# Leaky relu in one ScalarE pass on SBUF, without a matmul seed, and with the loops written out, in a two-layer graph network kernel

## The chip, the cores and the metric

One core of a Trainium2 chip. The metric is device time in microseconds (us) for one execution. PE is the matmul engine (TensorE), ACT is ScalarE, DVE is VectorE, POOL is GpSimd, SP is the queue that issues nearly all DMAs.

## What is computed

x is 2048 x 256, adj 2048 x 2048. The first layer is graph attention with 4 heads of 256 features, the second a mean over neighbours.

```python
def _L0_gnn_ref(h, adj_mat, W, a):
    ht = (h @ W).reshape(N, N_HEADS, N_HIDDEN).transpose(1, 0, 2)
    src = jnp.einsum('hnd,hd->hn', ht, a_src)
    dst = jnp.einsum('hnd,hd->hn', ht, a_dst)
    e = jax.nn.leaky_relu(src[:, :, None] + dst[:, None, :], SLOPE) + adj_mat[None]
    att = jax.nn.softmax(e, axis=-1)
    h_prime = jnp.einsum('hij,hjd->hid', att, ht)
    return h_prime.mean(axis=0)

def _L1_gnn_ref(input_features, adj, W, b):
    A = (adj != 0).astype(input_features.dtype)
    hidden = input_features @ W + b
    deg = jnp.sum(A, axis=0)
    return A @ hidden / deg[:, None]

h = jnp.maximum(_layernorm(x, axis=-1), 0.0)
x = x + _L0_gnn_ref(h, adj, L0_gnn_W, L0_gnn_a)
h = jnp.maximum(_layernorm(x, axis=-1), 0.0)
x = x + _L1_gnn_ref(h, adj, L1_gnn_W, L1_gnn_b)
```

## The kernel before

Every engine has a program of its own, in an order written by hand; semaphores tie them. There are three stages.

**Start (0 to about 84 us).** x is normalized, h and W are transposed and split into fp16 high and low parts, `weigh(g)` (L805) makes h W in 32 groups, ACT writes its high half (`hw_high`, L562) and DVE its low half (`hw_low`, L1068). The rows src and dst of the four heads are found; `D` (`dst_rows`) holds dst of each head on all partitions, `src` (`src_bias`) one column for each unit. Units 0 to 4 of the attention are already interleaved here.

**Attention (about 84 to 500 us).** A block is 128 rows of the adjacency (`ib`, 16 of them), a unit one head of a block (`u = 4 ib + h`, 64 of them). Leaky relu is built as 0.01 (s + d) + relu(0.99 (s + d)), all scaled by the slope ahead of time. Unit u passes through:

- `relu_term` (L569), ACT: relu((1 - slope)/slope (src + dst)) into the PSUM tensor `R` (`ps_relu`, four of the eight banks, one buffer for all units). It waits for the logits of unit u-1, the last reader of R.
- `seed` (L826), PE: four matmuls of 12 rows x 512 that add the linear part of dst to R. Unit u+4's seed stands in the middle of the 16 high matmuls of unit u (`multiply`, L836).
- `logits` (L1076), DVE: R plus the adjacency row (`ADJ`), negated, into `E[:, h]` on SBUF for heads 0 to 2 and into `ADJ` itself for head 3, with the row's minimum. It waits for the seed and, for heads 0 to 2, for `probs_lo` of unit u-4, the last reader of E.
- `exp` (L585), ACT, in place, with the row's sum; `row_inverse` (L1099), DVE.
- `high` (L593), ACT: the probabilities' fp16 high half `PA`; `low` (L1091), DVE: the low half `PB`.
- `transpose_hi`, `transpose_lo` (L326, L334), SP: DMA transposes to `TA`, `TB`, each with two buffers.
- `multiply`, `multiply_low` (L836, L849), PE: 16 matmuls of 512 columns and 16 of 256 for each unit, summed over the block's heads in PSUM.

In slot u the engines are at different units. ACT's order is high(u+2), relu(u+5), exp(u+4). DVE's is logits(u+4), row_inverse(u+3), low(u+2). SP's is transpose_hi(u+2), transpose_lo(u+2). PE's is multiply(u) with seed(u+4) in it, multiply_low(u). Once in a block there are besides: on DVE `x1_sum`, `x1_stats` (h = 0), `hidden` (h = 1), `norm1`, `mask_rows` (h = 2) and `count_rows` (h = 3); on ACT `h1_relu`; on PE `transpose_h1` and `hidden`; on SP the load of x for the residual, two stores, and the load of the adjacency block two blocks ahead (1 MB, after transpose_lo in h = 1).

**Aggregation (about 500 us to the end).** The mask columns, cast by ACT, times the hidden rows on PE; `out_half`, `half_x1`, `finish` and `store` bring out the rows.

`block_loop` (L261) writes out the first four blocks and the last two (on DVE the last four) and runs the others in a hardware loop; the aggregation has such loops too. In a looped block the addresses come from registers, and an increment of a semaphore that nobody reads (`passed_...`) stands behind many waits.

## Time and profile before

| | |
|---|---|
| time, median of 3 runs | 575.63 us (573.85 to 581.57) |
| profiled execution, first to last instruction | 574.3 us |
| PE busy | 516.8 us (90%) |
| ACT busy | 455.0 us (79%) |
| DVE busy | 427.4 us (74%) |
| POOL busy | 31.5 us (5%) |
| mean granted TensorE clock | 0.984 |

The profiled execution's span is within the range of the timed runs and 1.3 us under their median. Busy shares are means over three stages that use the engines differently, so they are to be read stage by stage. A row of the timeline gives start, duration, engine, line, operation, tiles, and in brackets the idle time of the engine before it and what ended it. Starts of consecutive instructions lie closer together than their durations, as they overlap by about 0.1 us.

### The profile page before, as it was taken

Reading aid. Unit: us, or ns where it says so; the run is one execution under the profiler, and the core shown is the slowest. Engines: PE = TensorE matmul, PEld = TensorE weight load, DVE = VectorE, ACT = ScalarE, POOL = GpSimd, SP = SyncE. Lnnn points to the kernel's source line nnn. Section 1 sums busy time; section 2 is a strip of 40 time slices with the busy share of each in tenths; the row PEclk is TensorE's granted clock in tenths of the full one; section 3 lists DMA queues with packets and bytes.
Section 4 is the critical chain, followed back from the end, with each engine's and each line's share of the span. In section 5 each row is a group of like instructions: output and inputs, shape, how many; then the busy total and the mean of one; then the engine's idle time right before and its main releaser. Section 6 shows DMA issues by size and latency. Waiting matters only on the chain.

```text
span 574.3 us, 8931 instructions
## 1 busy us (share of the span) xinstructions
PE 516.8 (90%) x3008; PEld 306.6 (53%) x3008; DVE 427.4 (74%) x571; ACT 455.0 (79%) x380; POOL 31.5 (5%) x65
## 2 busy tenths in 40 slices
PE   7997889998989979798989998898989897988896
PEld 6743335544545545454545555454645554666785
DVE  6577868898979797888889898998989896221111
ACT  3476977999879797989998988999999985445570
POOL 3100000000000000000000000000000000002121
PEclk8899999999989999999999999999999999989999
DMA  8026437999999999999999999999999999958511
GB/s 311 11 94 275 88 60 136 232 201 228 210 195 235 179 233 187 216 205 229 201 229 214 222 223 203 234 212 226 205 232 218 212 217 206 195 163 220 128 57 37
DMA packets 300281, 108.78 MB, mean 189 GB/s; under 512 B 284736, under 2 KB 295376, under 8 KB 297696
## 3 DMA queue, kind: packets, MB, share of 16 engines
q1 hardware_dynamic: 300224, 108.45, 88.4%
q8 instruction: 14, 0.23, 0.2%
q14 instruction: 11, 0.09, 0.0%
q10 hardware_dynamic: 32, 0.01, 0.0%
HBM read 30.81 MB, written 6.32 MB: 65 GB/s over the span
## 4 chain that ended last, share of the span: by engine, by line
SPq 25%; ACT 18%; issue 15%; PE 15%; DMA 13%; DVE 13%; DVEq 0%; ACTq 0%; POOLq 0%
SPq L332 13%; SPq L340 7%; ACT logits L590 6%; PE ps_relu L911 6%; ACT probs_hi L598 5%; DMA probs_hi_t<-probs_hi 5%; DVE probs_lo L1096 5%; DMA x<-in_x 3%; PE ps_q L845 3%; ACT ps_relu L582 3%; SPq L349 2%; PE ps_q L821 2%; DVE logits L1087 1%; DMA mask_t<-mask_t 1%; PE ps_relu L744 1%
## 5 line engine op out<-in xcount | busy, mean ns | idle before, releaser
L845 PE MATMUL ps_q<-h_w_split,probs_hi_t 128*128 128x512 f16 x1024 | 244.9, 383 | 31.0 <-DMA probs_hi_t<-probs_hi 29.5
L845 PEld LDWEIGHTS ps_q<-h_w_split,probs_hi_t 128*128 128x128 f16 x1024 | 94.5, 98 | 143.4 <-issue 27.6
L582 ACT ACTIVATE ps_relu<-dst_rows,src_bias 128x2048 f32<-128x2048 f32 x63 | 123.9, 1967 | 42.5 <-DVE small L1087 42.3
L1087 DVE CUSTOM_DVE_ANT_0 logits<-ps_relu,adj_rows 128x2048 f32<-128x2048 f32 x48 | 109.9, 2289 | 21.4 <-PE ps_relu L831 19.9
L854 PE MATMUL ps_q<-h_w_split,probs_lo_t 128*128 128x256 f16 x1024 | 122.2, 273 | 0.6 <-DMA probs_lo_t<-probs_lo 0.6
L1096 DVE SCALAR_TENSOR_TENSOR probs_lo<-logits,small,probs_hi 128x2048 f16<-128x2048 f32 x48 | 112.7, 2348 | 8.7 <-ACT probs_hi L598 8.7
L854 PEld LDWEIGHTS ps_q<-h_w_split,probs_lo_t 128*128 128x128 f16 x1024 | 100.1, 98 | 24.6 <-DMA probs_lo_t<-probs_lo 1.1
L590 ACT ACTIVATE logits<-logits,small 128x2048 f32<-128x2048 f32 x48 | 95.4, 1989 | 0.0
L598 ACT ACTIVATE probs_hi<-logits,small 128x2048 f16<-128x2048 f32 x48 | 95.4, 1988 | 0.0
L911 PE MATMUL ps_relu<-hidden_split,mask_columns 128*128 128x512 f32 x240 | 58.1, 400 | 5.8 <-ACT mask_columns L644 4.3
L911 PEld LDWEIGHTS ps_relu<-hidden_split,mask_columns 128*128 128x128 f32 x240 | 45.6, 192 | 16.3 <-ACT mask_columns L644 3.0
L821 PE MATMUL ps_q<-w_split,h_split 128*128 128x512 f16 x192 | 43.8, 380 | 6.6 <-DVE h_w_split L1071 6.6
L1230 DVE SCALAR_TENSOR_TENSOR out_rows<-ps_relu,rdeg,out_half_x 128x256 f32<-128x256 f32 x16 | 7.7, 484 | 43.2 <-POOL out_half_x L483 29.8
L1087 DVE CUSTOM_DVE_ANT_0 adj_rows<-ps_relu,adj_rows 128x2048 f32<-128x2048 f32 x16 | 36.6, 2291 | 2.4 <-DVE mask_t L991 2.2
L1096 DVE SCALAR_TENSOR_TENSOR probs_lo<-adj_rows,small,probs_hi 128x2048 f16<-128x2048 f32 x16 | 37.5, 2344 | 0.1
L821 PEld LDWEIGHTS ps_q<-w_split,h_split 128*128 128x128 f16 x192 | 17.8, 98 | 31.1 <-DVE h_w_split L1071 8.8
L598 ACT ACTIVATE probs_hi<-adj_rows,small 128x2048 f16<-128x2048 f32 x16 | 31.8, 1988 | 2.6 <-DMA probs_hi_t<-probs_hi 2.6
L644 ACT ACTIVATE mask_columns<-mask_t 128x1024 fp32r (+1 forms) x26 | 26.3, 1053 | 8.5 <-DMA mask_t<-mask_t 8.2
L590 ACT ACTIVATE adj_rows<-adj_rows,small 128x2048 f32<-128x2048 f32 x16 | 31.9, 1993 | 0.4 <-DVE small L1087 0.4
L465 POOL TENSOR_SCALAR small<-small 128x1 f32<-128x1 f32 x16 | 3.6, 224 | 468.1 <-DVE small L1129 468.1
L831 PE MATMUL ps_relu<-dst_pieces,pick_rows 12*128 12x512 bf16 x256 | 25.3, 386 | 3.8 <-ACT ps_relu L582 3.2
L1071 DVE SCALAR_TENSOR_TENSOR h_w_split<-ps_q,h_w_split 128x512 f16<-128x512 f32 x32 | 21.3, 685 | 9.6 <-ACT h_w_split L565 9.6
(106 smaller groups left out, 334.6 us busy)
## 6 DMA issues: line engine op xcount, KB each, us to landing
adj_rows<-in_adj SPq DMA_DIRECT2D x16, 1024.0 KB, 6.4
dst_rows<-dst_scratch SPq DMA_DIRECT2D x4, 1024.0 KB, 5.9
x_all<-in_x SPq DMA_DIRECT2D x4, 512.0 KB, 6.9
x<-in_x SPq DMA_DIRECT2D x16, 128.0 KB, 2.6
x_scratch<-x SPq DMA_DIRECT2D x16, 128.0 KB, 1.8
out<-out_rows SPq DMA_DIRECT2D x16, 128.0 KB, 1.7
hidden_scratch<-hidden SPq DMA_DIRECT2D x15, 128.0 KB, 2.2
hidden_in<-hidden_scratch SPq DMA_DIRECT2D x2, 768.0 KB, 5.4
```

Of the source, the lines that this page charges most:

```text
L332: sp.dma_start_transpose(TA[:, e, :, :], PA[:, e, :]).then_inc(hi_in[e], 16)
L340: sp.dma_start_transpose(TB[:, e, :, :], PB[:, e, :]).then_inc(lo_in[e], 16)
L582: nc.scalar.activation(R[:, :], rows, ACT.Relu, scale=(1.0 - SLOPE) / SLOPE, bias=src[:, bass.ds(u, 1)]).then_inc(relu_ready, 1)
L590: nc.scalar.activation(rows, rows, ACT.Exp, scale=-1.0, bias=nmax[:, h:h + 1], accum_out=rsum[:, h:h + 1]).then_inc(probs_ready, 1)
L598: nc.scalar.activation(PA[:, h % 2, :], logits_of(h, parity), ACT.Copy, scale=rinv[:, h:h + 1])\
L644: last = nc.scalar.activation(mask_of(q, j)[:, :, half * P // 2:(half + 1) * P // 2].rearrange("p (c s) m -> p c s m", s=2), rows, ACT.Copy)
L821: last = nc.tensor.matmul(PW[g % 4][:, :], HS[:, left, k, b * P:(b + 1) * P], WS[:, right, k, c], start=(i == 0), stop=(i == 5))
L845: last = nc.tensor.matmul(ACC[parity][:, :], TA[:, e, b, :], H[:, h, b, :], start=(h == 0 and b == 0), stop=False)
L854: last = nc.tensor.matmul(ACC[parity][:, F:2 * F], TB[:, e, b, :], H[:, h, b, 0:F], start=False, stop=(h == HEADS - 1 and b == NB - 1))
L911: last = nc.tensor.matmul(AC[j], mask_of(q, j)[:, b, :], HO[:, b, :], start=(b == 0), stop=(b == NB - 1))
L1087: nc.vector.tensor_tensor_reduce(out=logits_of(h, parity), in0=R[:, :], in1=ADJ[:, parity, :], scale=-1.0, scalar=3.0e38, op0=ALU.add, op1 ...
L1096: nc.vector.scalar_tensor_tensor(PB[:, h % 2, :], logits_of(h, parity), rinv[:, h:h + 1], PA[:, h % 2, :], ALU.mult, ALU.subtract).then_in ...
```

## The change

Leaky relu is one ACTIVATE with its own function (`Prelu`, alpha = slope). For heads 0 to 2 its result goes into `E[:, h]` on SBUF, and DVE adds the adjacency there in place; for head 3 it goes into R. The matmul seeds are gone. The waits move: ACT's leaky relu waits for `probs_lo` of unit u-4 (heads 0 to 2) or for the logits of unit u-4 (head 3), and no longer for the logits of u-1; DVE's logits wait for the leaky relu alone. The scales that the old form needed are dropped from `src` and `WAX`. All hardware loops are written out, on all engines, with the `passed_...` increments taken away.

```diff
@@ leaky relu, ACT @@
-            def relu_term(u, h):
+            def leaky_term(u, h):
 
                 rows = D[:, h, :]
-                if isinstance(u, int) and u == 0:
+                if u == 0:
                     act.wait_ge(src_ready, 1)
                     act.wait_ge(dst0_spread, 1)
                     rows = R[:, :]
-                else:
-                    act.wait_ge(logits_ready, u)
-                if isinstance(u, int) and 1 <= u <= HEADS:
+                if 1 <= u <= HEADS:
                     act.wait_ge(dst_in[h], 16)
-                if not isinstance(u, int):
-                    act.sem_inc(passed_act, 1)
-                nc.scalar.activation(R[:, :], rows, ACT.Relu, scale=(1.0 - SLOPE) / SLOPE,
-                                     bias=src[:, bass.ds(u, 1)]).then_inc(relu_ready, 1)
+                if past(u, HEADS):
+                    if h < HEADS - 1:
+                        act.wait_ge(probs_lo_ready, u - HEADS + 1)
+                    else:
+                        act.wait_ge(logits_ready, u - HEADS + 1)
+                nc.scalar.activation(leaky_of(h), rows, ACT.Prelu, bias=src[:, u:u + 1],
+                                     alpha=SLOPE).then_inc(leaky_ready, 1)
...
+        def leaky_of(h):
+
+            return E[:, h, :] if h < HEADS - 1 else R[:, :]
@@ seeds, PE @@
-            def seed(u, h):
-
-                pe.wait_ge(relu_ready, u + 1)
-                for c in range(4):
-                    rows = slice(32 * c, 32 * c + 3 * HEADS)
-                    last = nc.tensor.matmul(R[:, BANK * c:BANK * (c + 1)],
-                                            SEL[rows, h:h + 1].to_broadcast([3 * HEADS, P]), DP[rows, :],
-                                            start=False, stop=True, skip_group_check=True)
-                last.then_inc(seeded, 1)
...
                 for b in range(NB):
-                    if b == NB // 2 and has(u + 4):
-                        seed(u + 4, h)
                     last = nc.tensor.matmul(ACC[parity][:, :], TA[:, e, b, :], H[:, h, b, :],
                                             start=(h == 0 and b == 0), stop=False)
...
-                if g % 5 == 0 and 1 <= g // 5 <= 4:
-                    seed(g // 5 - 1, g // 5 - 1)
@@ logits, DVE @@
-                if past(u, HEADS) and h < 3:
-                    vec.wait_ge(probs_lo_ready, u - HEADS + 1)
-                vec.wait_ge(seeded, u + 1)
-                if not isinstance(u, int):
-                    vec.sem_inc(passed_vec, 1)
-                nc.vector.tensor_tensor_reduce(out=logits_of(h, parity), in0=R[:, :], in1=ADJ[:, parity, :],
+                vec.wait_ge(leaky_ready, u + 1)
+                nc.vector.tensor_tensor_reduce(out=logits_of(h, parity), in0=leaky_of(h), in1=ADJ[:, parity, :],
                                                scale=-1.0, scalar=3.0e38, op0=ALU.add, op1=ALU.min,
                                                accum_out=nmax[:, h:h + 1]).then_inc(logits_ready, 1)
@@ scales @@
-                last = nc.vector.tensor_scalar(WAX[:, :, c, 32 * c:32 * c + 4 * HEADS],
-                                               WAP.rearrange("p k q h -> p k (q h)"), SLOPE, None, ALU.mult)
+                last = nc.vector.tensor_copy(WAX[:, :, c, 32 * c:32 * c + 4 * HEADS],
+                                             WAP.rearrange("p k q h -> p k (q h)"))
...
-                ACT.Copy, scale=(1.0 - SLOPE) / SLOPE).then_inc(src_ready, 1)
+                ACT.Copy).then_inc(src_ready, 1)
@@ loops: SP, ACT and PE; DVE alike with last=4 @@
             def body(ib, parity):
                 for h in range(HEADS):
                     slot(ib, h, parity)
-            block_loop(pe, body)
+            for ib in range(NB):
+                body(ib, ib % 2)
@@ loops of the aggregation, on PE; the other engines alike @@
-            with pe.Fori(2, NB // BUFS) as quad:
+            for quad in range(2, NB // BUFS):
                 for j in range(BUFS):
                     aggregate(BUFS * quad + j, j)
```

## Rows read from the trace of the kernel before

**Rows 1.** Page part 1, engines over the span: busy us (share) xinstructions.

```profile
PE 516.8 (90%) x3008; PEld 306.6 (53%) x3008; DVE 427.4 (74%) x571; ACT 455.0 (79%) x380; POOL 31.5 (5%) x65
```

**Rows 2.** Busy time by stage: window, us, engines, PEclk, DMA share, GB/s.

```profile
40.00:84.00 44.00, 36.35 (x168) 14.62 (x168) 35.27 (x48) 33.84 (x42) 0.00 (x0) 1.00 0.50 144
...
261.00:442.00 181.00, 168.22 (x1057) 95.14 (x1055) 162.25 (x197) 165.98 (x120) 5.58 (x14) 1.00 1.05 219
```

**Rows 3.** Timeline, ACT, first and last relu of the looped part: start, us, what.

```profile
89.13 1.97 ACT L582 ACTIVATE ps_relu<-dst_rows,src_bias 128x2048 f32<-128x2048 f32 x1 [3.64 <-DVE small L1087]
...
466.47 1.95 ACT L582 ACTIVATE ps_relu<-dst_rows,src_bias 128x2048 f32<-128x2048 f32 x1
```

**Rows 4.** Timeline, one unit from relu to relu on ACT, PE and DVE.

```profile
306.85 1.97 ACT L582 ACTIVATE ps_relu<-dst_rows,src_bias 128x2048 f32<-128x2048 f32 x1 [1.45 <-DVE small L1087]
...
308.75 1.99 ACT L590 ACTIVATE logits<-logits,small 128x2048 f32<-128x2048 f32 x1
...
308.87 0.40 PE L831 MATMUL ps_relu<-dst_pieces,pick_rows 12*128 12x512 bf16 x4 [0.27 <-ACT ps_relu L582]
...
309.52 2.28 DVE L1087 CUSTOM_DVE_ANT_0 logits<-ps_relu,adj_rows 128x2048 f32<-128x2048 f32 x1
...
312.63 1.95 ACT L582 ACTIVATE ps_relu<-dst_rows,src_bias 128x2048 f32<-128x2048 f32 x1
```

**Rows 5.** Timeline, DVE in one block: its logits at both ends, its waits.

```profile
304.35 2.29 DVE L1087 CUSTOM_DVE_ANT_0 logits<-ps_relu,adj_rows 128x2048 f32<-128x2048 f32 x1 [0.16 <-issue]
...
312.86 2.35 DVE L1096 SCALAR_TENSOR_TENSOR probs_lo<-logits,small,probs_hi 128x2048 f16<-128x2048 f32 x1 [0.68 <-ACT probs_hi L598]
...
325.81 0.48 DVE L1114 SCALAR_TENSOR_TENSOR x<-ps_q,small,x 128x256 f32<-128x256 f32 x1 [0.49 <-DMA x<-in_x]
...
330.01 2.29 DVE L1087 CUSTOM_DVE_ANT_0 logits<-ps_relu,adj_rows 128x2048 f32<-128x2048 f32 x1 [0.16 <-issue]
```

**Rows 6.** Groups by line and form: xcount | busy us, mean ns | idle before.

```profile
L582 ACT ACTIVATE ps_relu<-dst_rows,src_bias 128x2048 f32<-128x2048 f32 x63 | 123.9, 1967 | 42.5 <-DVE small L1087 42.3
...
L1087 DVE CUSTOM_DVE_ANT_0 logits<-ps_relu,adj_rows 128x2048 f32<-128x2048 f32 x48 | 109.9, 2289 | 21.4 <-PE ps_relu L831 19.9 <-issue 1.3
...
L831 PE MATMUL ps_relu<-dst_pieces,pick_rows 12*128 12x512 bf16 x256 | 25.3, 386 | 3.8 <-ACT ps_relu L582 3.2
```

**Rows 7.** Busy time by stage: one transpose alone, the adjacency load, a hole.

```profile
62.00:66.00 4.00, 3.17 (x18) 1.20 (x16) 3.97 (x7) 4.00 (x5) 0.00 (x0) 1.00 0.71 133
...
392.00:394.00 2.00, 2.00 (x13) 0.87 (x10) 1.89 (x3) 2.00 (x3) 0.00 (x0) 1.00 1.04 340
...
407.00:408.00 1.00, 1.00 (x6) 0.86 (x5) 1.00 (x1) 1.00 (x1) 0.77 (x2) 1.00 0.76 148
```

**Rows 8.** Table of waits, 84 to 500 us: total us, times, longest us.

```profile
ACT ps_relu L582 <- DVE small L1087: 38.5, 35, 3.6
...
PE ps_q L845 <- DMA probs_hi_t<-probs_hi: 29.5, 16, 3.3
...
DVE logits L1087 <- PE ps_relu L831: 19.9, 18, 3.6
```

**Rows 9.** Timeline, PE behind a late transpose and DVE behind PE.

```profile
160.71 3.20 PE L845 MATMUL ps_q<-h_w_split,probs_hi_t 128*128 128x512 f16 x8 [3.10 <-DMA probs_hi_t<-probs_hi]
...
164.43 2.29 DVE L1087 CUSTOM_DVE_ANT_0 logits<-ps_relu,adj_rows 128x2048 f32<-128x2048 f32 x1 [3.62 <-PE ps_relu L831]
```

**Rows 10.** Timeline, SP's queue, transposes issued behind adjacency loads, two blocks apart.

```profile
100.81 5.13 SPq L332 DMA_TRANSPOSE probs_hi_t<-probs_hi  x1
...
152.82 5.35 SPq L332 DMA_TRANSPOSE probs_hi_t<-probs_hi  x1
```

**Rows 11.** Timeline, before the loop: relu 1 and a starved DVE.

```profile
46.66 1.97 ACT L582 ACTIVATE ps_relu<-dst_rows,src_bias 128x2048 f32<-128x2048 f32 x1 [2.95 <-DVE small L1087]
...
51.64 0.69 DVE L1071 SCALAR_TENSOR_TENSOR h_w_split<-ps_q,h_w_split 128x512 f16<-128x512 f32 x1 [1.77 <-ACT h_w_split L565]
```

**Rows 12.** Timeline, the only table load of the kernel.

```profile
1.21 1.28 ACT L507 ACT_TABLE_LOAD   x1 [1.21 <-PEq L1252]
```

More of the change, by code:

```diff
@@ L253, in has @@
         def has(u):
[L255 removed]
+            return 0 <= u < UNITS
         def past(u, least):
[L259 to L269 removed]
+            return u >= least
         def final(ib):
[L272 removed]
+            return ib == NB - 1
         def logits_of(h, parity):
             return E[:, h, :] if h < HEADS - 1 else ADJ[:, parity, :]
+        def leaky_of(h):
+            return E[:, h, :] if h < HEADS - 1 else R[:, :]
         block = ctx.enter_context(nc.Block())
@@ L425, in store @@
                 sp.wait_ge(out_ready, 2 * c + t + 1)
-                if not isinstance(c, int):
-                    passed(c)
-                rows = paired(out)[:, bass.ds(c, 1), t, :].rearrange("p b f -> p (b f)")
+                rows = paired(out)[:, c:c + 1, t, :].rearrange("p b f -> p (b f)")
                 sp.dma_start(rows, OUT[:, t, :]).then_inc(out_stored[t], 16)
@@ L436, in _ @@
                     transpose_mask(11 + 2 * q)
-            with sp.Fori(2, CH) as c:
+            for c in range(2, CH):
                 for t in range(2):
@@ L488, in _ @@
             pool.wait_ge(x1_in[1], 16)
-            with pool.Fori(1, NB // BUFS - 1) as quad:
+            for quad in range(1, NB // BUFS - 1):
                 for j in range(BUFS):
@@ L687, in body @@
                     slot(ib, h, parity)
-            block_loop(act, body)
+            for ib in range(NB):
+                body(ib, ib % 2)
             cast(1, 0, 2)
@@ L712, in _ @@
                     cast((j + BUFS) // 2, j % 2, j)
-            with act.Fori(1, NB // BUFS - 1) as quad:
+            for quad in range(1, NB // BUFS - 1):
                 for j in range(BUFS):
@@ L901, in body @@
                     slot(ib, h, parity)
-            block_loop(pe, body)
+            for ib in range(NB):
+                body(ib, ib % 2)
             def aggregate(q, j, lo=0, hi=NB):
@@ L1206, in body @@
                     slot(ib, h, parity)
-            block_loop(vec, body, last=4)
+            for ib in range(NB):
+                body(ib, ib % 2)
             x1_sum(NB - 1, 1)
@@ L1234, in _ @@
                 finish(j // 2, j % 2, j)
-            with vec.Fori(1, NB // BUFS - 1) as quad:
+            for quad in range(1, NB // BUFS - 1):
                 for j in range(BUFS):
```

102 lines of the change are left out of this document (28 added, 74 removed).

## The prediction, made before the changed kernel ran

> **What bounds the kernel now.** I read the busy shares first: no engine is idle enough to be ignored, PE, ACT and DVE are busy 90%, 79% and 74% of the span [rows 1]. The stage view says where: in the attention loop, 261 to 442 us, PE is busy 168.22 of 181 us, ACT 165.98, DVE 162.25, and the DMA share is 1.05 [rows 2]. So the reader should not look for one bound but for what each of four resources needs per block of four units, and what couples them. The pace: ACT's relu for unit 5 starts at 89.13 and that for unit 63 at 466.47 [rows 3]. That is 58 units in 377.3 us, 6.51 us a unit, 26.0 us a block.
>
> *ACT.* The timeline shows one unit in which ACT never stops: relu 306.85, exp 308.75, then the pass that writes probs_hi, next relu 312.63 [rows 4], that is 5.78 us. Four of them and about 0.3 us for the block's small relu (an estimate) make a floor of 23.4 us.
>
> *DVE.* From one block's logits at 304.35 to the next block's at 330.01 is 25.66 us, in which DVE waited 0.68 us for ACT and 0.49 us for the load of x [rows 5]; the unbracketed gaps are a further 0.1 or so. Floor 24.4 us, or 24.9 if the x load stays late.
>
> *PE.* 168.22 busy in 181 us is 24.2 us per 26.0, of which the seeds take 25.3/64 = 0.40 us a unit [rows 2, 6]. Without them the floor is 22.6 us.
>
> *DMA.* In 62 to 66 us one transpose runs alone and moves 133 GB/s x 4 us = 0.53 MB, in about 2.5 us at a share near 1.15 (my estimate from the share, 0.71 x 4 = 2.84 share-us). With eight transposes, 22.7 share-us at 1.15, 19.8 us; the adjacency block's 1 MB at 340 GB/s, 3.1 us; three 128 KB transfers, about 1.5 us [rows 7]. Floor 24.4 us. There are holes today: 0.76 in 407 to 408 us [rows 7].
>
> So four floors of 22.6 to 24.4 us stand under a period of 26.0 us. The missing 1.6 us is coupling. The table of waits names it: from 84 to 500 us ACT waits 38.5 us before its relu for DVE's logits, DVE 19.9 us before its logits for PE's seeds, PE 29.5 us for transposes of the high halves [rows 8]. These are one ring. All units pass through the one PSUM buffer: relu writes it, PE adds to it, DVE reads it, and only then may the next relu start. Relu starts at 306.85, the seed at 308.87, logits run from 309.52 to 311.80, and the next relu could start some 0.2 us later [rows 4]: 5.2 us round, if nobody is late. But DVE's four slots in a block are unequal (it has the x sum and statistics in one, the mask in another), and ACT, tied to the end of logits, can't work ahead in a long slot; in the short one it falls behind and DVE then waits for it, the 0.68 us of [rows 5]. And because the seed sits in the middle of PE's multiply, each late transpose reaches DVE: at 160.71 PE had waited 3.10 us for a transpose, and DVE's next logits, at 164.43, had waited 3.62 us for PE [rows 9].
>
> **The change, part by part.**
>
> *Seeds gone.* 256 small matmuls, 25.3 us of PE [rows 6], and with them ACT to PE to DVE. A late transpose now delays only PE, which has 22.6 us of work in the block and can catch up. What DVE's 19.9 us of waits [rows 8] bought is free.
>
> *Relu replaced by leaky relu.* The old relu takes 1.967 us [rows 6]. An ACTIVATE with an SBUF result takes 1.99 us (exp) [rows 4]. The trace has no leaky relu; from below nothing speaks for less than 1.95, from above I take exp's 1.99. The later ACTIVATE starts 1.89 to 1.99 us after the earlier one anyway, so three in four cost 0 to 0.02 us more, under 0.1 us a block. The Trainium skill, ScalarE: Activation LUTs, section on what happens when an exp ACTIVATE runs, says that ScalarE reaches PSUM faster than SBUF, which speaks against moving the result; the rows put that at 0.02 us here, which moves nothing.
>
> *Logits in place.* The old op is 2.289 us with one input in PSUM [rows 6]. The nearest row with both tensor inputs in SBUF is probs_lo at 2.35 us [rows 5]. I take 2.29, with 2.23 and 2.35 as ends: 0.2 us a block either way.
>
> *The waits.* Relu u no longer waits for logits u-1. Instead, for heads 0 to 2, leaky relu u waits for probs_lo u-4, and DVE's logits lose that wait. Behind it in ACT's queue stand exp u-1 and probs_hi u-2. Is the new wait late? probs_lo u-4 ends DVE's slot just before logits u-1; the old wait was for the end of that logits. So it comes one logits, 2.3 us, earlier in every slot. ACT then runs its leaky relu under DVE's logits, and exp follows with nothing lost. Only a DVE slot longer than 6.3 us (2.4 to the end of logits, then 312.63 - 308.75 = 3.9 for exp and probs_hi [rows 4]) makes ACT wait, and shorter slots give it back. Head 3 still uses PSUM, but its predecessor there is four units old.
>
> *Loops written out.* Ten blocks on most engines, six on DVE's eight that were looped, lose register and branch work. Two blocks that are written out already took 152.82 - 100.81 = 52.0 us from one long transpose issue behind an adjacency load to the next but one [rows 10], 26.0 a block, the average. I put it at 0. If the waits it hides behind go, some tenths on SP's queue could come back; if code loading costs, below.
>
> *WAX, src and the scale* change constants only: 0.
>
> *Before the loop.* There ACT waited 2.95 us at 46.66 for the first logits, with PE's h·W results queued behind it, and DVE starved 1.77 us at 51.64 [rows 11]. The new leaky relu 1 depends on neither. DVE is busy 35.27 of 44 us there [rows 2], so at most 4 us; I take 2.5.
>
> *After the loop*, from about 500 us, nothing of the change acts: 0.
>
> **Sum.** What is late next? DVE (24.4 to 24.9) and DMA (24.4) together. Two floors so close do not overlap perfectly; I take 24.8 us a block. 14.5 blocks x (26.0 - 24.8) = 17.4 us, and 2.5 before: 20 us. The profiled execution's span is 574.3, the median of runs 575.6; 575.6 - 20 gives 556 us. At the floor of 24.4 and 4 us before, 575.6 - 27 = 548.
>
> **Rivals.**
>
> *A: DMA takes the place of the ring.* For it: the share is 1.05 already and the transposes are on one queue; a hole in it can't be made up. Against it: holes at 0.76 exist and shrink if results come sooner. If it keeps 25.5 us: 14.5 x 0.5 + 2.5 = 10 us, 566 us, within 2%. At 25.9: 572.
>
> *B: a table switch.* Leaky relu might not share an activation table with exp; then each unit has two loads. The one load in this trace, ahead of everything, took 1.28 us [rows 12]. ACT's unit becomes 5.78 + 2.56 = 8.34 us: 58 x (8.34 - 6.51) = 106, and 5 x 2.56 = 13 before the loop, some 695 us. Relu, exp and copy show one load between them; leaky relu is not shown. The Trainium skill, ScalarE: Activation LUTs, section on table sets, says cheap functions such as relu and copy are filler in every set, and puts a switch with its drain at about 2.7 us; by that price each unit would lose 5.4 us and the kernel would pass 850. Its kind speaks for a free leaky relu.
>
> *C: the logits slow down*, because all of its streams now are in SBUF beside ACT's and the DMA's. DVE is the bound, so 3 x d a block. Break-even is d = 20/(14.5 x 3) = 0.46 us; slower by over 2% from 0.72 us, logits at 3.0 us, time 587. Against it: probs_lo, all SBUF, takes 2.35 [rows 5].
>
> *D: the written-out code must be loaded* and stalls an engine. Break-even is 2 us a block over ten blocks, slower by 2% from 3.2: 588 us. Against it: the two written-out blocks of [rows 10].
>
> **Numbers.** Forecast 0.62; A 0.24; B 0.05; C 0.04; D 0.05. A difference of about 2% is what a measurement of this kernel can tell from no change: below 564.1 is faster. The forecast gives faster 0.62 and A's quick edge 0.03; same is the rest of A and the mild half of C and D, 0.26; slower B and the rest, 0.09. The range runs from 547 to 571: from both floors met to DMA at 25.8; left out are B, the bad ends of C and D, and a little of A, under 0.2.
>
> **What would show it.** No PE wait in front of DVE's logits. ACT's wait before its first op of a unit for probs_lo, small. Starts of that op 6.2 us apart on average; PE's share of waits for transposes up, as PE becomes the engine with slack. Leaky relu near 1.99 us, logits near 2.29. DMA share above 1.08. Wrong would be: a table load in the loop; DMA share unchanged with a period of 25.5 or more (A); logits over 2.5 us (C); idle time put down to nothing but issue on several engines at once (D).

## The result, and the profile after

The changed kernel takes 568.81 us, the median of four runs (567.44 to 570.46), beside 576.3 us for the kernel before (573.85 to 581.57, four runs). The ratio is 0.9864, with a 95% interval of 0.9832 to 0.9896: a gain of 7.5 us where 20 were forecast. Here and below a ratio is against the kernel before, timed beside it. The ratios leave out executions more than 1.5% above the fastest of their kernel, which show a lower granted clock, while medians and ranges in brackets hold them. The profiled execution spans 567.2 us beside 574.3, so there are 7.1 us to find in the two traces.

Start with the pace, as the prediction did. These are the two groups of the leaky relu in the view of one source line, 80 to 530 us (least, median and most ns, then the first and last start):

```profile
L556 ACT ACTIVATE logits<-dst_rows,src_bias x44: 1985/1990/2007, 84.0 to 456.4; 128x2048 f32<-128x2048 f32 x44
L556 ACT ACTIVATE ps_leaky<-dst_rows,src_bias x15: 1950/1951/1955, 95.5 to 463.1; 128x2048 f32<-128x2048 f32 x15
```

Unit 5 starts at 84.0 and unit 63 at 463.1: 379.1 us for 58 units, 26.1 us a block. Before it was 377.3 us, 26.0 a block [rows 3]. The attention loop, where 17.4 us were to be won, took 1.8 us more. Below, "pace" is always this number: start of unit 5 to start of unit 63, times 4/58.

Busy shares and stages of the changed kernel: the page's part 1, and the table of windows (us, engines, PEclk, DMA share, GB/s):

```profile
PE 500.5 (88%) x2752; PEld 307.1 (54%) x2752; DVE 423.1 (75%) x571; ACT 456.2 (80%) x380; POOL 60.7 (11%) x65
```

```profile
40.00:84.00 44.00, 35.89 (x161) 14.95 (x160) 36.60 (x49) 35.59 (x42) 0.00 (x0) 1.00 0.49 144
...
261.00:442.00 181.00, 159.12 (x924) 93.79 (x925) 156.59 (x193) 163.19 (x118) 19.19 (x14) 0.96 1.08 214
```

The 256 small matmuls are gone (3008 to 2752, [rows 1]), yet PE, DVE and ACT are all less busy in 261 to 442 us than before [rows 2]. Three engines with more idle time and no faster pace: something else sets it. The table of waits, 84 to 500 us, says what they wait for (total us, times, longest):

```profile
DVE x L1063 <- DMA x<-in_x: 47.9, 14, 5.3
PE ps_q L805 <- DMA probs_hi_t<-probs_hi: 47.4, 18, 4.9
...
ACT probs_hi L572 <- DMA probs_hi_t<-probs_hi: 17.4, 14, 2.4
ACT logits L564 <- DVE small L1038: 11.4, 16, 0.9
...
ACT logits L556 <- DVE probs_lo L1047: 8.7, 12, 1.7
```

Compare with [rows 8]. DVE's 19.9 us for the seeds and ACT's 38.5 us for the logits are gone, and the new wait for probs_lo is the small one forecast, 8.7 us. Another was not forecast: ACT's exp waits 11.4 us for its own logits, once in each block. In their place all three engines wait for transfers. PE's wait for high transposes was 29.5 us, and DVE's wait before the x sum was, in the same view of the kernel before:

```profile
DVE x L1114 <- DMA x<-in_x: 11.4, 12, 4.3
```

The chain of work that ended last, in one block (start, us, what), shows how they hang together:

```profile
308.57 7.33 DMA probs_hi_t<-probs_hi
315.98 2.01 ACT probs_hi L572
317.99 0.77 SPq L313
318.87 2.51 DMA x<-in_x
321.40 0.49 DVE x L1063
```

The high transpose queued behind the 1 MB adjacency load takes 7.33 us; ACT's pass into that transpose's source buffer waits for it; the next transpose waits for ACT; the load of x stands behind that in SP's queue; and DVE waits 3.08 us for x (its row in the timeline, below). The same five links come again 26.2 us later, at 334.76. No matmul stands in this chain.

```profile
321.40 0.48 DVE L1063 SCALAR_TENSOR_TENSOR x<-ps_q,small,x 128x256 f32<-128x256 f32 x1 [3.08 <-DMA x<-in_x]
```

The costs of single instructions came out as forecast; these are groups of the page (count, busy us, mean ns, idle before):

```profile
L1038 DVE CUSTOM_DVE_ANT_0 logits<-logits,adj_rows 128x2048 f32<-128x2048 f32 x48 | 109.3, 2276 | 0.0
...
L556 ACT ACTIVATE logits<-dst_rows,src_bias 128x2048 f32<-128x2048 f32 x47 | 93.8, 1995 | 8.8 <-DVE probs_lo L1047 8.7
L442 POOL TENSOR_SCALAR small<-small 128x1 f32<-128x1 f32 x16 | 30.8, 1927 | 440.3 <-DVE small L1074 440.3
...
L556 ACT ACTIVATE ps_leaky<-dst_rows,src_bias 128x2048 f32<-128x2048 f32 x16 | 31.3, 1955 | 0.0
```

So where did 7.1 us come from? Unit 5 starts 5.1 us sooner (84.0 against 89.13), unit 63 only 3.4 us sooner (463.1 against 466.47). The rest lies at the end. PE's timeline, first the kernel before, then the changed one:

```profile
507.91 2.76 PE L911 MATMUL ps_relu<-hidden_split,mask_columns 128*128 128x512 f32 x6 [2.63 <-ACT mask_columns L644]
...
527.72 11.04 PE L911 MATMUL ps_relu<-hidden_split,mask_columns 128*128 128x512 f32 x48
540.40 29.30 PE L911 MATMUL ps_relu<-hidden_split,mask_columns 128*128 128x512 f32 x128 [1.64 <-ACT mask_columns L644]
```

```profile
505.88 1.66 PE L870 MATMUL ps_leaky<-hidden_split,mask_columns 128*128 128x512 f32 x6 [0.50 <-ACT mask_columns L617]
...
522.94 40.05 PE L870 MATMUL ps_leaky<-hidden_split,mask_columns 128*128 128x512 f32 x176
```

Call the start of that last long run of matmuls P. P comes at 522.94 instead of 527.72, 4.8 us sooner, and from P to the end it takes 44.3 us instead of 46.6, 2.3 less. The sum is the 7.1.

### The profile page after: what moved, and what is told of

Its sections match the earlier page's. It is cut to its first block, busy times and chain, and to the rows that moved or that the text cites. A ratio compares the mean times of both kernels' runs of the same rounds, so it can differ in the third digit from the quotient of the medians.

```text
span 567.2 us, 7420 instructions
## 1 busy us (share of the span) xinstructions
PE 500.5 (88%) x2752; PEld 307.1 (54%) x2752; DVE 423.1 (75%) x571; ACT 456.2 (80%) x380; POOL 60.7 (11%) x65
## 4 chain that ended last, share of the span: by engine, by line
DVE 23%; DMA 22%; PE 21%; ACT 17%; issue 11%; SPq 4%; POOL 0%; POOLq 0%; ACTq 0%; DVEq 0%
DMA probs_hi_t<-probs_hi 14%; DVE probs_lo L1047 9%; ACT probs_hi L572 7%; PE ps_leaky L870 7%; DVE logits L1038 7%; PE ps_q L805 6%; DMA x<-in_x 6%; ACT logits L564 4%; PE ps_q L793 3%; SPq L313 2%; ACT ps_leaky L556 2%; DMA hidden_in<-hidden_scratch 1%; PE ps_q L814 1%; PE ps_leaky L716 1%; ACT logits L556 1%
## 5 line engine op out<-in xcount | busy, mean ns | idle before, releaser
L805 PE MATMUL ps_q<-h_w_split,probs_hi_t 128*128 128x512 f16 x1024 | 248.2, 399 | 48.8 <-DMA probs_hi_t<-probs_hi 47.4
L805 PEld LDWEIGHTS ps_q<-h_w_split,probs_hi_t 128*128 128x128 f16 x1024 | 102.6, 102 | 173.2 <-DMA probs_hi_t<-probs_hi 52.0
L814 PEld LDWEIGHTS ps_q<-h_w_split,probs_lo_t 128*128 128x128 f16 x1024 | 99.8, 98 | 25.5 <-DMA probs_lo_t<-probs_lo 2.5
L1038 DVE CUSTOM_DVE_ANT_0 logits<-logits,adj_rows 128x2048 f32<-128x2048 f32 x48 | 109.3, 2276 | 0.0
L564 ACT ACTIVATE logits<-logits,small 128x2048 f32<-128x2048 f32 x48 | 95.8, 1995 | 11.4 <-DVE small L1038 11.4
L556 ACT ACTIVATE logits<-dst_rows,src_bias 128x2048 f32<-128x2048 f32 x47 | 93.8, 1995 | 8.8 <-DVE probs_lo L1047 8.7
L442 POOL TENSOR_SCALAR small<-small 128x1 f32<-128x1 f32 x16 | 30.8, 1927 | 440.3 <-DVE small L1074 440.3
L870 PE MATMUL ps_leaky<-hidden_split,mask_columns 128*128 128x512 f32 x240 | 56.4, 393 | 0.8 <-ACT mask_columns L617 0.5
L870 PEld LDWEIGHTS ps_leaky<-hidden_split,mask_columns 128*128 128x128 f32 x240 | 44.7, 188 | 10.8 <-ACT mask_columns L617 0.9
L1063 DVE SCALAR_TENSOR_TENSOR x<-ps_q,small,x 128x256 f32<-128x256 f32 x16 | 7.7, 484 | 57.1 <-DMA x<-in_x 47.9
L1174 DVE SCALAR_TENSOR_TENSOR out_rows<-ps_leaky,rdeg,out_half_x 128x256 f32<-128x256 f32 x16 | 7.6, 483 | 41.1 <-POOL out_half_x L456 24.7
L1038 DVE CUSTOM_DVE_ANT_0 adj_rows<-ps_leaky,adj_rows 128x2048 f32<-128x2048 f32 x16 | 36.7, 2291 | 0.5
L556 ACT ACTIVATE ps_leaky<-dst_rows,src_bias 128x2048 f32<-128x2048 f32 x16 | 31.3, 1955 | 0.0
```

What stands on the lines that cost most here:

```text
L442: nc.gpsimd.tensor_scalar(veps[:, :], mv[:, 1:2], EPS, None, ALU.add).then_inc(veps_ready, 1)
L556: nc.scalar.activation(leaky_of(h), rows, ACT.Prelu, bias=src[:, u:u + 1], alpha=SLOPE).then_inc(leaky_ready, 1)
L564: nc.scalar.activation(rows, rows, ACT.Exp, scale=-1.0, bias=nmax[:, h:h + 1], accum_out=rsum[:, h:h + 1]).then_inc(probs_ready, 1)
L805: last = nc.tensor.matmul(ACC[parity][:, :], TA[:, e, b, :], H[:, h, b, :], start=(h == 0 and b == 0), stop=False)
L814: last = nc.tensor.matmul(ACC[parity][:, F:2 * F], TB[:, e, b, :], H[:, h, b, 0:F], start=False, stop=(h == HEADS - 1 and b == NB - 1))
L870: last = nc.tensor.matmul(AC[j], mask_of(q, j)[:, b, :], HO[:, b, :], start=(b == 0), stop=(b == NB - 1))
```

## The experiments

Spans and paces in one table; each run is told below it. "P to end" is there only where the run says something about the end. Each row is one trace. e11 has the attention code of the changed kernel and needs 377.0 us for the 58 units, the changed kernel 379.1, so paces 0.1 or 0.2 apart are not told apart. The paces in the expectations are up to 0.2 higher than those of the table. e16 is told by its times alone.

| kernel | span | pace, us a block | P | P to end |
|---|---|---|---|---|
| before | 574.3 | 26.0 | 527.7 | 46.6 |
| after | 567.2 | 26.1 | 522.9 | 44.3 |
| e1, written out, old form | 580.1 | 26.9 | 535.8 | 44.3 |
| e5, looped, leaky form | 570.0 | 25.9 | 522.3 | 47.7 |
| e13, e5 with the end written out | 567.1 | 25.8 | 522.2 | 44.9 |
| e2, x first | 569.7 | 25.9 | | |
| e6, adjacency behind the high transpose | 570.1 | 26.1 | | |
| e7, adjacency on POOL's queue | 567.3 | 26.1 | | |
| e8, a quarter of the adjacency | 536.8 | 23.8 | | |
| e9, before with 608 of 2048 columns | 551.8 | 24.7 | | |
| e10, after plus 512 KB a block | 591.4 | 27.8 | | |
| e3, adjacency in four parts | 616.8 | 29.4 | | |
| e4, e2 and e3 together | 618.2 | 29.7 | | |
| e11, after with the coarse wait | 571.5 | 26.0 | 524.0 | 47.5 |
| e12, only SP's attention looped | 586.0 | 26.9 | | |
| e14, before, PE's attention out | 586.1 | 26.8 | | |
| e15, before, ACT's attention out | 575.3 | 26.1 | | |

### Which half of the change did what

**e1_loops_only**: the changed kernel with the old relu, seeds and scales put back.

```diff
-                nc.scalar.activation(leaky_of(h), rows, ACT.Prelu, bias=src[:, u:u + 1],
-                                     alpha=SLOPE).then_inc(leaky_ready, 1)
+                nc.scalar.activation(R[:, :], rows, ACT.Relu, scale=(1.0 - SLOPE) / SLOPE,
+                                     bias=src[:, u:u + 1]).then_inc(relu_ready, 1)
```

> The loops written out as in the changed kernel, but leaky relu built as before (relu into PSUM, seed matmuls, wait for the logits of the unit before). If the two parts are independent and the written-out loops cost nothing, this stands at the time before less what the aggregation stage gave (that stage became 5 us shorter): about 571 us. If written-out code costs the attention loop time that leaky relu had to win back (rival D of the prediction), it is over 580 us. If it is the loops alone that brought the whole gain, it is 569 us or less and leaky relu is worth nothing.

Measured: 581.25 us (578.0 to 581.95), ratio 1.0032 [1.0002, 1.0062]. The pace is 26.9 us. Against the kernel before as timed beside it that is some 2 us more. Writing the loops out alone gains nothing: 58 units take 12.4 us longer than before, and half of it comes back between there and the end (span +5.8). Against this kernel the leaky form is worth 12 us. It is written-out code, then, that costs the attention, as the expectation's second case says.

**e5_leaky_in_loops**: the kernel before, loops as they were, with the leaky form (the same lines the other way round, relu for the leaky function).

> The other half of the change alone: the kernel before with its hardware loops kept, and the one-pass relu into E on SBUF, the logits added in place, no seeds, the moved waits. The function is Relu in place of the leaky one (the negative side's slope is left out of the result; the pass is the same in shape and place). e1 showed the written-out loops alone at 580.1 us of span, with 27.1 us a block where the looped kernel before had 26.2. If the loops' extra instructions on SP's queue are a help (they space the DMA issues), this runs faster than the changed kernel: 560 to 566 us, about 25.5 us a block. If the DMA ring sets the period whatever the instruction stream, it is 26.3 us a block and, with the looped aggregation 5 us longer, 571 to 574 us.

Measured: 574.04 us (568.88 to 576.74), ratio 0.9945 [0.9913, 0.9978]; span 570.0, pace 25.9. The leaky form alone is worth 3 us of the median, 4.3 of the span. P is at 522.28 us, as in the changed kernel, but P to the end takes 47.7. The pace is that of the kernel before, so the loops' form is not what keeps it up.

### Is it the order in SP's queue, or the amount that is moved?

The chain above suggests an order: the x load behind a transpose, a transpose behind the adjacency. Five runs change the order and leave every byte.

**e2_x_first**: `load_residual` ahead of the slot's high transpose.

```diff
+                if h == 3 and not final(ib):
+                    load_residual(ib)
                 if has(u + 2):
                     transpose_hi(u + 2, h % 2)
...
-                if h == 3 and not final(ib):
-                    load_residual(ib)
```

> The changed kernel with one line moved: on SP's queue the residual's x load goes ahead of the transpose of the high half in slot h = 3, not behind it. No byte of DMA work is added or taken away. Theory 1 (order): DVE's 48 us of waits for x are a queue's order; they vanish, and the period falls from 26.3 us towards the 24.8 us of the prediction, 14 x 1 to 1.5 us, time 548 to 556 us. Theory 2 (capacity): the DMA engines have 26 us of work in each block; the wait only moves to another place, time 564 us or more.

Measured: 569.33 us (568.89 to 571.48), ratio 0.984 [0.9807, 0.9872], no difference from the changed kernel's. The edit did what it was to do, and it did not pay. The table of waits of this kernel, 84 to 500 us:

```profile
PE ps_q L805 <- DMA probs_hi_t<-probs_hi: 47.0, 21, 4.7
ACT probs_hi L572 <- DMA probs_hi_t<-probs_hi: 29.1, 15, 5.4
DVE hidden L1085 <- PE ps_q L832: 28.5, 14, 5.3
DVE x L1063 <- DMA x<-in_x: 23.1, 13, 2.7
```

DVE's wait for x halves, from 47.9 to 23.1 us, and what it loses reappears as 28.5 us for PE, itself behind transposes, and as 29.1 instead of 17.4 on ACT.

**e3_adj_split** and **e4_both_orders**: the 1 MB load in four parts of 256 KB, spread over the slots h = 1 to 3; e4 is e2 and e3 together.

```diff
+                if h >= 2 and ib + 2 < NB:
+                    load_adj_part(ib + 2, parity, 1 if h == 2 else 3)
...
-                    load_adj(ib + 2, parity)
+                    load_adj_part(ib + 2, parity, 0)
+                if h == 2 and ib + 2 < NB:
+                    load_adj_part(ib + 2, parity, 2)
```

> The changed kernel with the 1 MB adjacency load cut into four loads of 256 KB that stand between the next transposes. The same bytes. Theory 1 (order): the transpose behind the load lands in about 5.5 us and not 7.3, PE's waits for it and ACT's wait for its buffer go, and the x load is issued 2 us earlier: 552 to 560 us. Theory 2 (capacity): 564 us or more.

> Both moves of SP's queue together. Theory 1: near the DVE floor of 24.4 us a block, 541 to 550 us, and DVE's share in the attention stage above 0.93. Theory 2: 564 us or more, DMA share above 1.1.

Measured: 618.7 us (616.32 to 618.92), ratio 1.0684 [1.0642, 1.0725]; and 622.7 us (620.0 to 624.24), ratio 1.0774 [1.0733, 1.0815]. Both lie far above what any theory gave, and they don't answer the question: the last part lands too late, and DVE's logits wait for it. From e3's table of waits, 84 to 500 us:

```profile
DVE logits L1045 <- DMA adj_rows<-in_adj: 86.8, 13, 7.5
```

They show that the adjacency has little slack in the last slot, not what its pieces cost.

**e6_adj_after_hi** and **e7_adj_on_pool**: e2, with the adjacency load behind the next high transpose instead of in front of it; or on POOL's queue, out of SP's order altogether.

```diff
                 if has(u + 2):
                     transpose_hi(u + 2, h % 2)
+                if h == 2 and ib + 2 < NB:
+                    load_adj(ib + 2, parity)
...
-                if h == 1 and ib + 2 < NB:
-                    load_adj(ib + 2, parity)
```

```diff
             for b in range(NB):
+                if b + 2 < NB:
+                    pool.wait_ge(probs_lo_ready, 4 * b + 4)
+                    nc.gpsimd.dma_start(ADJ[:, b % 2, :], adj[(b + 2) * P:(b + 3) * P, :]).then_inc(adj_pool[b % 2], 16)
                 rstd_of(b)
```

> e2 (x load first) with the 1 MB adjacency load moved behind the transpose of the high half in slot h = 2, not ahead of it. e2's chain showed a ring: that transpose, 8.2 us from issue to landing behind the load, holds the probabilities' buffer, ACT's probs_hi two units on waits 2.1 us for it, and ACT has no other wait. Theory R (that buffer's ring): the wait goes, ACT's floor of 23.4 and DVE's of 24.4 us rule, 24.6 to 25.3 us a block, 545 to 556 us. Theory C (DMA capacity): what the high half gains the low half and the next unit lose, 26 us a block, 564 us or more.

> e2 with the adjacency load issued from POOL's queue, which is idle, so that no transpose stands behind it in a queue. The bytes are the same and the 16 engines are shared. Theory R: the transpose lands in 5 to 6 us, no wait of ACT for it: 545 to 556 us. Theory C: DMA share as high, time within 1% of e2's 569 us. A third outcome, DVE waiting for a late adjacency block, would say that POOL's way of issuing is slow.

Measured: 569.83 us (568.9 to 571.86), ratio 0.9872 [0.9817, 0.9927]; and 572.35 us (568.75 to 596.41), ratio 0.99 [0.9864, 0.9937]. Pace 26.1 in both. The waits change hands once more: in e6 PE waits 32.5 us for low transposes and DVE 26.8 us for the adjacency, while PE's wait for high ones falls to 16.8 us; in e7 PE waits 28.4 us for low transposes and DVE 31.1 us for a store of the hidden rows. Compare what the DMA engines do in 100 to 440 us, in the changed kernel, in e6 and in e7 (windows; the last two columns are DMA share and GB/s):

```profile
100.00:440.00 340.00, 299.09 (x1740) 176.36 (x1738) 293.31 (x361) 306.84 (x219) 35.68 (x26) 0.96 1.09 215
```

```profile
100.00:440.00 340.00, 297.02 (x1739) 174.90 (x1737) 296.36 (x363) 308.58 (x221) 35.65 (x26) 0.97 1.09 214
```

```profile
100.00:440.00 340.00, 298.19 (x1732) 176.35 (x1730) 293.90 (x361) 304.58 (x219) 43.44 (x39) 0.96 1.11 213
```

Three orders, three sets of waits, and one rate, 213 to 215 GB/s at a share of 1.09 to 1.11. The equal rate is no evidence of its own: equal bytes at an equal pace give it. That the pace stays is the finding, and it holds for these orders only, as e6 has a new late transfer of its own, the adjacency.

e7 also takes up a rival: that SP's queue, which hands out its transfers in order, is the bound, and not the engines that carry them. With 1 MB a block taken out of that queue the pace is still 26.1. Its trace fits that: POOL issues the adjacency load at 305.12, and SP's low transpose, whose source is ready at 309.57, then still needs 3.88 us to be issued (the chain of this kernel), although no load stands in front of it in SP's queue. At 294.45 another low transpose took 1.69 us in all.

```profile
305.12 0.60 POOL L448 DMA_DIRECT2D adj_rows<-in_adj  x1 [4.46 <-DVE probs_lo L1049]
...
309.57 3.88 SPq L320
```

The next runs change the amount.

**e8_adj_quarter**: e2, which from block 2 on loads 512 of the 2048 adjacency columns (0.79 MB a block less). **e9_before_less_adj**: nearly the same relief for the kernel before, 608 columns that shift with the block (0.74 MB less). The diff is e8's.

```diff
-                sp.dma_start(ADJ[:, parity, :], adj[ib * P:(ib + 1) * P, :]).then_inc(adj_in[parity], 16)
+                c = slice(0, N) if ib == 1 else slice(BANK * (ib // 4), BANK * (ib // 4 + 1))
+                sp.dma_start(ADJ[:, parity, c], adj[ib * P:(ib + 1) * P, c]).then_inc(adj_in[parity], 16)
```

> e2 with only a quarter of each adjacency block loaded from block 2 on (512 of 2048 columns; the rest of the buffer is stale, so the result is not the reference's). It takes 0.75 MB or 2.3 us of transfer out of each block and leaves every transpose. Both theories say faster; how far tells which bound is next: DVE's floor of 24.4 us a block gives 545 us; if capacity was the bound, 26.2 - 2.3 = 23.9 would lie under DVE's floor and the DMA share drops below 1.05.

> The kernel before, with only 608 of 2048 columns of each adjacency block loaded from block 2 on (0.74 MB less a block; the rest is stale, so the result is not the reference's). The same relief as e8 gave the changed form with x first (24.0 us a block). If the DMA engines also bound the kernel before (theory C throughout), it falls as e8 did, by 2.2 us a block, to 24.0 and about 545 us. If its own ring through the one PSUM buffer was a second bound just beneath (theory of the prediction), it stops at 25 to 25.7 us a block, 557 to 566 us, and the difference to e8 is what the leaky form is worth once the DMA engines are relieved.

Measured: 538.22 us (537.85 and 538.6), ratio 0.933 [0.9265, 0.9394]; and 555.18 us (553.63 to 555.72), ratio 0.961 [0.9556, 0.9665]. Windows of e8, then of e9, 100 to 440 us:

```profile
100.00:440.00 340.00, 316.94 (x1907) 190.00 (x1904) 322.59 (x397) 332.32 (x241) 38.43 (x28) 0.99 1.09 203
```

```profile
100.00:440.00 340.00, 326.21 (x2050) 184.41 (x2049) 315.48 (x383) 323.00 (x233) 11.16 (x28) 1.00 1.03 197
```

With fewer bytes the leaky form runs at 23.8 us a block with ACT busy 98% of the time and DVE 95%. So the engines can do it: no floor of theirs stands at 26. The expectation of e8 missed twice. The pace lies under the 24.4 that it gave DVE, and the DMA share, which was to fall below 1.05, stays at 1.09: the share does not tell how near to its limit a loop is.

e9 lies between its two cases. With the ring of PSUM, seed and logits in place and fewer bytes, the pace falls from 26.0 to 24.7. So the transfers held back the kernel before too, by 1.3 us a block at least. Between e9 and e8 the two forms differ by 17 us of median, 15 of span, of which 58/4 x (24.7 - 23.8) = 13 are in the loop: the ring that the prediction saw was there, under the transfers. This figure is rough, since e8 also has its loops written out, the x load first and 96 columns less.

**e10_extra_half_mb**: the changed kernel plus a copy of 512 KB inside DRAM in each of 14 blocks.

```diff
+                if h == 0 and ib < NB - 2:
+                    sp.dma_start(extra_dram[ib * 64:(ib + 1) * 64, :], adj[ib * 64:(ib + 1) * 64, :]).then_inc(extra_in, 16)
```

> The changed kernel with one more DMA in each of 14 blocks: 512 KB of the adjacency copied to a scratch in device memory, issued in slot h = 0, far from the 1 MB load. Nothing waits for it. Theory C (capacity): every block pays its transfer, 0.52 MB at some 340 GB/s, 1.5 us, 14 x 1.5 = 22 us: 590 us. Theory R (only the transpose behind the adjacency load matters): slot h = 0 has slack, under 1% more, 574 us at most.

Measured: 595.25 us (593.19 and 597.31), ratio 1.0301 [1.0215, 1.0387]: 26 us more than the changed kernel, 1.9 us for each copy, and the pace goes from 26.1 to 27.8. Nothing waits for the copy's result. It stands in SP's queue in front of the next transpose, so alone it would not tell that queue from the DMA engines; e7 does. The expectation for capacity, 590 us, was 5 us too low. Its window:

```profile
100.00:440.00 340.00, 285.20 (x1630) 164.99 (x1628) 275.87 (x340) 288.90 (x206) 32.94 (x24) 0.95 1.08 220
```

Less data is faster, more is slower, and neither the other orders (e2, e6) nor another queue (e7) change the pace by more than 0.3: the time that the transfers take on the DMA engines bounds the attention loop. The prices of a block agree with that: 0.52 MB more costs 1.7 us (e10 against after), 0.79 MB less gives back 2.1 us (e8 against e2), where ACT, busy 98%, is the next limit. It does not mean that the DMA engines are never idle. Cut into 85 stretches of 4 us, 100 to 440 us of the changed kernel has 13 with a share under 1.0, the least 0.80. What makes these holes is open.

### The end of the kernel

**e11_casts_wait_all_masks**: in the changed kernel, the wait that the looped casts had. Before, `cast` waited in a loop for `16 * CH`, all mask transposes; written out it waits for its own.

```diff
-                    act.wait_ge(mask_in[half], 16 * (c + 1))
+                    act.wait_ge(mask_in[half], 16 * CH if c >= 4 else 16 * (c + 1))
```

> The changed kernel with the one wait put back that the hardware loop of the aggregation had: the casts of chunks 4 to 7 wait for all 16 mask transposes, not for their own. If that wait is what the written-out loops gave in the last stage, PE stalls again by 1.6 to 2.7 us before its last 128 matmuls and the time is 570 to 572 us. If the stage gained by something else, it stays at 568.8.

Measured: 575.77 us (572.92 to 579.92), ratio 0.997 [0.993, 1.0011]; span 571.5. The stall is back in PE's timeline (start, us, what, wait):

```profile
523.98 11.04 PE L870 MATMUL ps_leaky<-hidden_split,mask_columns 128*128 128x512 f32 x48
537.94 29.31 PE L870 MATMUL ps_leaky<-hidden_split,mask_columns 128*128 128x512 f32 x128 [2.92 <-ACT mask_columns L617]
```

From P to the end it takes 47.5 us instead of 44.3. That one wait is the 2 to 3 us that the written-out end gains. The rest of the 4.3 us of span, 1.1 us, lies ahead of P, where the edit changes nothing. The medians differ by 7 us, more than the 570 to 572 expected, and no trace places the difference beyond 4.3 us.

**e13_leaky_loops_tail_out**: e5 with only the aggregation of ACT, PE and DVE written out.

```diff
-            with act.Fori(1, NB // BUFS - 1) as quad:
+            for quad in range(1, NB // BUFS - 1):
...
-            with pe.Fori(2, NB // BUFS) as quad:
+            for quad in range(2, NB // BUFS):
```

> The best of both, if the parts add: attention and SP's and POOL's streams in hardware loops as before, leaky form (Relu stands for the leaky function, so the values differ), and the last aggregation's loops of ACT, PE and DVE written out, so that a mask cast waits for its own transposes. Additive: the attention stage ends at 496.4 us as in e5 and the rest takes 67.6 us as in the change, so a span of 564 and a time of 564 to 567, some 3 us under the change. Rival (the attention stage of e5 was short by chance, the transfers set both alike): the stage ends near 499.6, the span is 567 as in the change. A rest of 73 us would say that the tail's gain was not in the mask wait.

Measured: 567.7 us (565.72 to 569.34), ratio 0.9818 [0.9767, 0.9869]; span 567.1. It does as well as the changed kernel without writing out the attention, and not measurably better (the intervals overlap). The additive sum of 564 missed: PE is through with the attention some 5 us sooner and then waits 3.01 us at 503.37 for a cast that stands behind the load of the hidden rows, so P stays at 522.2. The 2.9 us of span under e5 come after P, as e11 says; the medians lie 6.3 us apart.

### What written-out attention code costs

**e12_only_sp_in_loops**: the kernel before with the attention of ACT, PE and DVE written out. **e14_before_pe_out**, **e15_before_act_out**, **e16_before_dve_out**: one engine each.

```diff
-            block_loop(pe, body)
+            for ib in range(NB):
+                body(ib, ib % 2)
```

> The kernel before with the attention loops of ACT, PE and DVE written out and SP's queue and all of the aggregation left in loops. e1 (all written out, old relu) needs 27.1 us a block, the kernel before 26.2. If SP's slower issue in its loop is what helps, this stays at 26.2 us a block, 574 to 577 us. If it is one of the others, it is at 27 us a block, 584 to 588 us.

> Before with PE's attention loop alone written out. If PE's own code (more instructions to fetch for it) makes the blocks longer, the period goes from 26.24 to about 27.1 us and the time to about 588 as in e12, and e15 and e16 stay at before's. If it takes all three engines, this is within 1% of before.

> Before with ACT's attention loop alone written out. If the looped form of ACT, which signals itself ahead of each relu and so issues it a little later, is what keeps PE's seeding in step, the time rises to about 588 here; if PE's code is the cause, it stays within 1% of before.

> Before with DVE's attention loop alone written out. If DVE's code is the cause of the 0.9 us a block, the time rises to about 588 here; if PE's or ACT's, it stays within 1% of before.

Measured: e12 588.06 us (587.24 to 588.91), ratio 1.0178 [1.0119, 1.0237]; e14 585.48 (582.69 to 587.87), 1.0116 [1.0046, 1.0186]; e15 576.81 (574.29 to 578.7), 0.9981 [0.9949, 1.0013]; e16 580.33 (574.22 to 583.6), 1.0048 [1.0009, 1.0087]. ACT's code costs nothing, DVE's little, and PE's makes up most of e12: paces of 26.8 and 26.9. It is hardly time in PE's own instructions: the seed's matmuls take 393 ns against 386 [rows 6]. e14's table of waits, 84 to 500 us, against [rows 8]:

```profile
ACT ps_relu L582 <- DVE small L1088: 49.2, 40, 3.6
...
PE ps_q L845 <- DMA probs_hi_t<-probs_hi: 33.8, 17, 3.2
DVE logits L1088 <- PE ps_relu L831: 31.2, 19, 3.9
```

The ring waits grew (DVE for the seeds from 19.9 to 31.2 us, ACT for the logits from 38.5 to 49.2), PE's own wait for transposes only from 29.5 to 33.8. Why written-out matmuls reach the seeds later is still open.

## Why the prediction was wrong, step by step

**The failed step is the DMA floor, "Floor 24.4 us", and with it the term 14.5 x (26.0 - 24.8) = 17.4 us.** The pace stayed at 26.1, and the term measured -1.8 us. The floor priced a transpose at 2.84 share-us, from one that ran alone, and let the engines work at a share of 1.15. The changed kernel's loop reaches 1.09 on average, and at 26.1 us a block it spends 1.09 x 26.1 = 28.4 share-us where my terms sum to 1.15 x 24.4 = 28.1 at most. The amount of work was nearly right; that a whole block keeps up 1.15 was not. At 1.09 the same sum gives 25.8. Of the 85 stretches of 4 us only 19 reach 1.15. A floor must be made with what a long stretch reaches: 1.05 over 181 us, with PE waiting for transposes, stood in [rows 2, 8]. Yet 1.09 is no limit either: kernels with these transfers reached 1.06 (e13) to 1.11 (e7) at nearly one pace.

568.8 us lies inside the range given, 547 to 571, but by the path of rival A and by two stages outside the loop, not by that of the forecast. That the total came this near is luck: the loop gave -1.8 us for 17.4, the start 5.1 for 2.5, and the end 3.7 for 0, in the profiled executions.

A block's eight transposes of 0.53 MB had 26.1 us less the 4.6 us that the prediction gave the other transfers [rows 7], some 197 GB/s. The Trainium skill, DMA: Bandwidth & Descriptors, section on latency and other measured facts, gives DMA transposes 261 GB/s in the less favourable layout and 350 to 400 in the other. By its lower figure, an estimate, the block would need 20.8 us; these runs differ from it, and the measurement decides.

**Rival A came true**, just beyond the far end of what it was given: "If it keeps 25.5 us ... At 25.9: 572". The pace stayed at 26.1. Its argument against itself, holes that shrink when results come sooner, did not hold.

**The ring** was real, but the prediction put all of the 1.6 us between the floors and the pace down to it. e9 keeps the ring and runs at 24.7, so 1.3 us of that were the transfers' before the change as well. What the ring added under them is some 13 us in the loop (e9 against e8, rough as said), and it shows only when the transfers are relieved. So the stall moved instead of ending: DVE's and ACT's waits for PE and DVE became waits for x and for transposes.

**ACT 23.4, DVE 24.4 to 24.9.** e8 runs at 23.8 a block. ACT's floor held; DVE's was 0.6 us too high at least.

**Leaky relu at 1.99 us, logits at 2.29**: measured 1.995 and 2.276. B (a second table load in the loop) and C are out: the changed kernel has one table load, at 1.19 us.

**The new wait** for probs_lo: small, as said, 8.7 us in 12 places. No PE wait stands in front of DVE's logits. But "exp follows with nothing lost" missed the 11.4 us in which exp waits for its logits, 0.7 us a block. The starts were to be 6.2 us apart, and 6.54 were measured. The DMA share was to be above 1.08 and came to 1.08 and 1.09, while PE waited 47.4 us for high transposes; both looked like the forecast's signs and were rival A's.

**Before the loop, 2.5 us**: right in kind, and low. The wait of 2.95 us at 46.66 is gone; unit 5 starts 5.1 us sooner in the profiled execution (over all traces at 84.0 to 86.6 us with the leaky form, at 87.9 to 91.7 with the old one), the first adjacency-delayed transpose 3.4 us sooner (97.39 against [rows 10]).

**Loops written out, put at 0**: with the old form it costs 12 us of attention, mostly through PE's code. With the leaky form it costs 5 us at most, and perhaps little: 58 units take 373.9 and 375.4 us looped (e13, e5), 379.1 and 377.0 written out (the changed kernel, e11), one trace each. Rival D had the sign, but neither the engine nor the mechanism is known to be its. The two written-out blocks of [rows 10] did not show it; why is open. The prediction also miscounts here: it is eight of DVE's blocks that were looped and are now written out, not six.

**After the loop, put at 0**: 2.3 us from a wait, `16 * CH`, that only the looped cast needed. It stood in the kernel's text and in the full diff, and I read past it, since I looked for the leaky relu there. The other 1.4 us, between unit 63's gain of 3.4 and P's of 4.8, go with a shorter stall of PE for a cast: 2.63 us before 507.91, and 0.50 before 505.88 in the changed kernel.

## What to carry to other kernels

When several floors lie within a few per cent, the one to price best is that of the shared resource: take the rate that a long, saturated stretch shows, never the best moment, and check it with a run that only adds a transfer nobody waits for, and one that moves a transfer to another queue. If moving a transfer moves the waits and not the time, stop reordering and move fewer bytes. When a loop is written out, read each wait in it: those that were made coarse to fit a loop are the gain, and the code itself can be a loss.

## What was not expected of the hardware

**A tiny POOL instruction takes 1.93 us instead of 0.22.** `rstd_of` adds a constant to a column of 128 numbers on POOL. Two rows of the timelines, first before, then after:

```profile
304.38 0.22 POOL L465 TENSOR_SCALAR small<-small 128x1 f32<-128x1 f32 x1 [24.99 <-DVE small L1129]
```

```profile
299.23 2.17 POOL L442 TENSOR_SCALAR small<-small 128x1 f32<-128x1 f32 x1 [23.66 <-DVE small L1074]
```

At 299.06 DVE's logits starts, 2.26 us long and now with both tensors in SBUF; POOL's instruction ends with it, at 301.40 against 301.32. Before, the same pass had one tensor in PSUM and POOL was through at once. The form is the cause, and not the written-out code: the mean over a kernel is 222 ns in e1 (old form, written out) and 1927 ns in e5 (leaky form, looped). It cost nothing here, as x_norm comes later.

The Trainium skill, VectorE: DVE Perf Modes, section on two Vector instructions with no wait between them, says that the interface through which DVE reads the second of two SBUF inputs is shared with GpSimd; the rows fit that, and no run here isolates the interface.

**The granted clock after a stall.** PE waits 2.40 us for a high transpose at 315.94 and its 16 matmuls then take 5.31 us; 16 others, at 307.96 without a wait, 3.62. Windows of the changed kernel around it (PEclk is the third number from the end):

```profile
315.00:316.00 1.00, 0.06 (x1) 0.06 (x2) 1.00 (x3) 0.02 (x2) 0.00 (x0) 1.00 1.14 226
316.00:321.00 5.00, 5.00 (x16) 1.95 (x17) 2.28 (x4) 5.00 (x4) 0.00 (x0) 0.66 1.03 203
321.00:324.00 3.00, 3.00 (x24) 2.14 (x22) 2.57 (x3) 3.00 (x3) 0.00 (x0) 1.00 1.14 209
```

In 315 to 316 us PE did nothing; in 316 to 321 the mean is 0.66, between its two levels of 1.2 and 2.4 GHz, so part of it went at the lower one. PE so pays for a late transfer twice, and the mean over the kernel fell from 0.984 to 0.960. It is not what holds the loop at 26.1: the chain of that block has no matmul in it, and PE, busy 159 of 181 us, has time to spare.
